# One input product, one output product and a row product for the direct term of a state-space layer

**Trace summary.** How to read it: one execution, slowest core, us unless ns; L and a number is a source line. 1 busy time by engine, 2 the same in 40 slices (tenths; PEclk the granted TensorE clock), 3 DMA queues, 4 the chain that set the end, 5 groups by cost and what they waited for, 6 DMA issues and landing times.

```text
span 563.4 us, 9232 instructions
## 1 busy us (share of the span) xinstructions
PE 525.9 (93%) x3004; PEld 378.2 (67%) x3004; DVE 385.5 (68%) x614; ACT 298.6 (53%) x508; POOL 161.6 (29%) x348
## 2 busy tenths in 40 slices
PE   3678999999999999999998899899999979999996
PEld 3366555455654566545643588698988968898986
DVE  2367777767779776777776446977778896646443
ACT  1222667657567665677677545345424743354442
POOL 3026573301003000474831045405142163031200
PEclk9989999789999999999999999999999989999999
DMA  8964446523344432444202320000000000101011
GB/s 209 311 100 67 83 69 124 102 40 52 64 76 68 66 50 47 73 77 77 38 2 76 101 106 1 1 2 0 0 0 1 1 0 2 39 0 37 1 37 38
DMA packets 20898, 31.55 MB, mean 56 GB/s; under 512 B 5440, under 2 KB 11328, under 8 KB 20096
## 3 DMA queue, kind: packets, MB, share of 16 engines
q1 hardware_dynamic: 20864, 31.12, 26.5%
HBM read 11.83 MB, written 2.10 MB: 25 GB/s over the span
## 4 chain that ended last, share of the span: by engine, by line
PE 76%; DVE 11%; ACT 4%; issue 3%; DMA 2%; SPq 1%; POOL 1%; DVEq 0%; ACTq 0%; POOLq 0%
PE bank L1252 50%; PE banks L1252 22%; DVE STK L1076 3%; DMA WRAW<-in_wqkv 2%; PE banks L368 2%; PE bank L1325 1%; DVE XH L361 1%; DVE STAT L343 1%; ACT STK L956 1%; DVE MX L1069 1%; DVE XN L376 1%; ACT PT L887 1%; DVE X L1200 1%; ACT PT L949 1%; SPq L452 1%
## 5 line engine op out<-in xcount | busy, mean ns | idle before, releaser
L1252 PE MATMUL bank<-STK 128*128 128x256 f32 (+1 forms) x1024 | 214.4, 325 | 5.1 <-ACT PT L887 2.8
L1252 PEld LDWEIGHTS bank<-STK 128*128 128x128 f32 (+1 forms) x1024 | 146.5, 191 | 71.1 <-ACT PT L887 49.6
L887 ACT ACTIVATE PT<-bank 128x512 f32<-128x512 f32 x256 | 148.1, 596 | 64.8 <-PE bank L1252 55.4
L1069 DVE TENSOR_REDUCE MX<-banks 128x2 f32<-128x1024 f32 x128 | 154.9, 1218 | 32.7 <-PE banks L1252 32.0
L1252 PE MATMUL banks<-XN,STK 128*128 128x512 f32 x384 | 101.6, 403 | 0.7 <-ACT STK L956 0.4
L1076 DVE TENSOR_TENSOR STK<-PT,STK 128x512 fp32r<-128x512 f32 (+1 forms) x68 | 57.1, 843 | 63.3 <-ACT STK L956 63.2
L949 ACT ACTIVATE PT<-banks,VEC_SB 128x512 f32<-128x512 f32 x64 | 44.1, 689 | 98.7 <-PE banks L1252 96.6
L1252 PE MATMUL banks<-STK 65*128 65x512 f32 x256 | 83.1, 407 | 2.6 <-DMA STK<-SRCK 2.0
L1252 PEld LDWEIGHTS banks<-XN,STK 128*128 128x128 f32 x384 | 69.2, 191 | 16.9 <-ACT STK L956 3.9
L1252 PE MATMUL bank<-PT,AO 128*32 128x512 f32 x512 | 69.9, 619 | 0.0
L1252 PEld LDWEIGHTS banks<-STK 65*128 65x128 f32 x256 | 49.1, 195 | 9.8 <-issue 2.3
(11 more groups left out here) (128 smaller groups left out, 538.5 us busy)
## 6 DMA issues: line engine op xcount, KB each, us to landing
STK<-SRCQ SPq DMA_DIRECT2D x128, 64.0 KB, 2.3
STK<-SRCK SPq DMA_DIRECT2D x128, 64.0 KB, 2.3
PT<-in_wmod SPq DMA_DIRECT2D x1, 2560.0 KB, 13.9
X<-in_x SPq DMA_DIRECT2D x4, 512.0 KB, 13.8
WRAW<-in_w SPq DMA_DIRECT2D x2, 1024.0 KB, 4.9
PT<-in_w SPq DMA_DIRECT2D x2, 1024.0 KB, 7.7
out_y<-X SPq DMA_DIRECT2D x8, 256.0 KB, 2.1
WRAW<-in_wqkv SPq DMA_DIRECT2D x1, 768.0 KB, 10.2
```

Source lines behind the costliest of these rows:

```text
L887: a.activation(PTV[:, kt, j, :], bank[4 + j % 2], ACT.Exp, scale=SCALE).then_inc(exp_done, 1)
L1069: v.reduce_max(MX[:, (s // 4) % 2, s % 4, 2 * half:2 * half + 2], PS1[:, 2 * half:2 * half + 2, :], AX_X).then_inc(s1_free, 1)
L1252: return nc.tensor.matmul(out_, lhsT, rhs, start=start, stop=stop, skip_group_check=True)
```

**Timings so far.**

- time, median of 3 runs: 567.21 us (564.96 to 573.38)
- span of the profiled execution: 563.4 us, within the times of the runs
- TensorE busy: 525.9 us (93%)
- VectorE busy: 385.5 us (68%)
- ScalarE busy: 298.6 us (53%)
- GpSimd busy: 161.6 us (29%)

**Computes.**

```python
def _s5(u, Lam_re, Lam_im, B_re, B_im, C_re, C_im, D_diag, log_step):
    Lam = Lam_re + 1j * Lam_im
    Lam_bar = jnp.exp(Lam * jnp.exp(log_step))
    B_bar = ((Lam_bar - 1.0) / Lam)[:, None] * (B_re + 1j * B_im)
    Bu = jnp.einsum('bld,pd->blp', u, B_bar)
    xs = scan over l of  xs[l] = Lam_bar * xs[l-1] + Bu[l]
    return 2.0 * jnp.einsum('blp,dp->bld', xs, C_re + 1j * C_im).real + D_diag * u

y_mod = _ln(y) * (1 + scale_a[:, None]) + shift_a[:, None]
y = y + gate_a[:, None] * _s5(y_mod, ...)
y_mod = (_ln(y) * (1 + scale_c[:, None]) + shift_c[:, None]) * (1 + scale_ff[:, None]) + shift_ff[:, None]
h = gelu(y_mod @ W1 + b1)
return y + gate_ff[:, None] * (h @ W2 + b2)
```

**Modification.** The two input products (real and rotated) become one: `T2` is made from the first product with its two halves of 64 partitions exchanged, in two instructions of 64 partitions, and the sign goes into the sine table. The two output products become one of `CYC - CYS`, where `CYS` exchanges the halves again. The direct term leaves TensorE: two rows for each batch (`D_diag * gate * (1 + scale)` and `D_diag * gate * shift`) are stored to DRAM, read back broadcast to all partitions, and GpSimd multiplies the normalised input by the first and adds product and second row to `x`.

```diff
@@ SyncE
+            sp.wait_ge(direct_ready, 1)
+            sp.dma_start(direct.rearrange("w b (k p) -> p (w b k)", p=P),
+                         DIRECT[:, :, :, :].rearrange("p w b k -> p (w b k)"),
+                         allow_slow_non_contiguous=True).then_inc(s_direct_out, 16)
...
+            sp.wait_ge(ffn["w2_lo"], W_CHUNKS)
+            sp.wait_ge(s_direct_out, 16)
+            sp.dma_start(WRAW[:, :], direct.rearrange("w b n -> (w b n)").partition_broadcast(P))\
+                .then_inc(s_direct_in, 16)
@@ GpSimd
             def gated_weights(j):
-                for i in range(2):
-                    g.tensor_tensor(WGF[:, i, :], WC[:, i, :],
-                                    GATE_A[:, bass.ds(j, 1), :].rearrange("p a n -> p (a n)"),
-                                    ALU.mult).then_inc(s5["wgf"], 1)
-                for k in range(KT):
-                    g.tensor_tensor(DGF[:, k, :], IDENT[:, :], DG[:, k, bass.ds(j, 1)].to_broadcast([P, P]),
-                                    ALU.mult).then_inc(s5["wgf"], 1)
+                g.tensor_tensor(WGF, WC, GATE_A[:, bass.ds(j, 1), :].rearrange("p a n -> p (a n)"), ALU.mult)\
+                    .then_inc(s5["wgf"], 1)
+
+            def direct_row(w, j):
+                return DROWS[:, w, bass.ds(j, 1), :].to_broadcast([P, TT, D])
+
+            def direct_product(f, j):
+                alone(pool, ln_xhat, norm_s5(f) + 1)
+                g.tensor_tensor(XHD, XH[:, :, :], direct_row(0, j), ALU.mult).then_inc(s5["xhd"], 1)
+
+            def direct_sum(j):
+                alone(pool, s5["xhd"], j + 1)
+                g.tensor_tensor(x_batch(j), x_batch(j), XHD, ALU.add).then_inc(s5["xhd_added"], 1)
+                alone(pool, s5["xhd_added"], j + 1)
+                g.tensor_tensor(x_batch(j), x_batch(j), direct_row(1, j), ALU.add).then_inc(s5["x_direct"], 1)
...
                     gated_weights(f - 1)
+                    direct_product(f, f - 1)
...
                 if isinstance(f, int) and f == 0:
                     pool.wait_ge(misc_free, ALL_TURNS)
                     state_inputs()
+                    pool.wait_ge(s_direct_in, 16)
                 if with_s5:
-                    alone(pool, s5["t2"], f)
+                    alone(pool, s5["t2"], 2 * f)
                     g.tensor_tensor(ROT, T1, T2, ALU.add).then_inc(s5["rot"], 1)
+                    direct_sum(f - 1)
@@ ScalarE
                     if with_s5 and ft == 3:
-                        act.wait_ge(s5["wgf"], 4 * j + 4)
-                        a.activation(WG[:, 0, :, :], WGF[:, :, :], ACT.Copy).then_inc(s5["wg_hi"], 1)
-                        a.activation(DGP[:, 0, :, :], DGF[:, :, :], ACT.Copy).then_inc(s5["wg_hi"], 1)
+                        act.wait_ge(s5["wgf"], j + 1)
+                        a.activation(WG[:, 0, :], WGF, ACT.Copy).then_inc(s5["wg_hi"], 1)
                     if with_s5 and ft == 5:
-                        for m in range(2):
-                            act.wait_ge(s5["cyf"], 2 * j + (m + 1))
-                            a.activation(CYP[:, m, 0, :], CYF[:, m, :], ACT.Copy).then_inc(s5["cy_hi"], 1)
+                        act.wait_ge(s5["xs"], j + 1)
+                        a.activation(CYP[:, 0, :], ROT, ACT.Copy).then_inc(s5["cy_hi"], 1)
@@ VectorE
                 if ft == 4:
-                    dve.wait_ge(s5["bu_full"], 2 * j + 1)
+                    dve.wait_ge(s5["bu_full"], j + 1)
                     v.tensor_tensor(T1, bank[S5_BANK], TAB_C, ALU.mult).then_inc(s5["t1"], 1)
-                    dve.wait_ge(s5["bu_full"], 2 * j + 2)
-                    v.tensor_tensor(T2, bank[S5_BANK + 1], TAB_S, ALU.mult).then_inc(s5["t2"], 1)
-                    dve.wait_ge(s5["wg_hi"], 2 * j + 2)
-                    lo_of(WG[:, 1, :, :], WGF[:, :, :], WG[:, 0, :, :]).then_inc(s5["wg_lo"], 1)
-                    lo_of(DGP[:, 1, :, :], DGF[:, :, :], DGP[:, 0, :, :]).then_inc(s5["wg_lo"], 1)
+                    for to, of in ((slice(0, NS), slice(NS, P)), (slice(NS, P), slice(0, NS))):
+                        v.tensor_tensor(T2[to, :], bank[S5_BANK][of, :], TAB_S[of, :], ALU.mult)\
+                            .then_inc(s5["t2"], 1)
+                    dve.wait_ge(s5["wg_hi"], j + 1)
+                    lo_of(WG[:, 1, :], WGF, WG[:, 0, :]).then_inc(s5["wg_lo"], 1)
                 if ft == 5:
...
-                    v.tensor_tensor(CYF[:, 0, :], STATE, TAB_C, ALU.mult).then_inc(s5["cyf"], 1)
-                    v.tensor_tensor(CYF[:, 1, :], STATE, TAB_S, ALU.mult).then_inc(s5["cyf"], 1)
+                    v.tensor_tensor(CYC, STATE, TAB_C, ALU.mult).then_inc(s5["cyc"], 1)
+                    for to, of in ((slice(0, NS), slice(NS, P)), (slice(NS, P), slice(0, NS))):
+                        v.tensor_tensor(CYS[to, :], STATE[of, :], TAB_S[of, :], ALU.mult).then_inc(s5["cys"], 1)
+                    dve.wait_ge(s5["cyc"], j + 1)
+                    dve.wait_ge(s5["cys"], 2 * j + 2)
+                    v.tensor_tensor(ROT, CYC, CYS, ALU.subtract).then_inc(s5["xs"], 1)
                 if ft == 6:
-                    for m in range(2):
-                        dve.wait_ge(s5["cy_hi"], 2 * j + (m + 1))
-                        lo_of(CYP[:, m, 1, :], CYF[:, m, :], CYP[:, m, 0, :]).then_inc(s5["cy_lo"], 1)
+                    dve.wait_ge(s5["cy_hi"], j + 1)
+                    lo_of(CYP[:, 1, :], ROT, CYP[:, 0, :]).then_inc(s5["cy_lo"], 1)
...
                     if with_s5 and ft == 3:
+                        dve.wait_ge(s5["xhd"], f)
...
                 if with_s5:
                     j = f - 1
+                    dve.wait_ge(s5["x_direct"], j + 1)
@@ TensorE
-                for m in range(2):
-                    parts(bank[S5_BANK + m], [(lambda p, k=k: WB[:, p, 2 * m + k, :], lambda q, k=k: XN2[:, k, q, :])
-                                              for k in range(KT)]).then_inc(s5["bu_full"], 1)
+                parts(bank[S5_BANK], [(lambda p, k=k: WB[:, p, k, :], lambda q, k=k: XN2[:, k, q, :])
+                                      for k in range(KT)]).then_inc(s5["bu_full"], 1)
...
                 for tt in range(TT):
                     at, into = slice(tt * P, (tt + 1) * P), bank[S5_BANK + tt // 2]
                     c0 = D * (tt % 2)
-                    parts(into[:, c0:c0 + D], [(lambda p, m=m: CYP[:, m, p, at], lambda q, m=m: WG[:, q, m, :])
-                                               for m in range(2)], stop=False)
-                    for k in range(KT):
-                        op = parts(into[:, c0 + k * P:c0 + (k + 1) * P],
-                                   [(lambda p: XN2[:, k, p, at], lambda q: DGP[:, q, k, :])],
-                                   start=False, stop=k == KT - 1)
+                    op = parts(into[:, c0:c0 + D], [(lambda p: CYP[:, p, at], lambda q: WG[:, q, :])])
```

More of the change, by code:

```diff
@@ L134, in cond_seq_kernel @@
 def cond_seq_kernel(nc, x, vecs, cond, wmod, bgate, wqkv, bv, wo, bo, w1_0, w2_0, b2_0,
-                    b_st, b_sw, c_st, c_sw, w1_1, w2_1, b2_1, out):
+                    b_st, b_sw, c_st, w1_1, w2_1, b2_1, direct, out):
     ctx = ExitStack()
@@ L168, in cond_seq_kernel @@
         DG = sb("DG", [P, KT, B])
+        DIRECT = sb("DIRECT", [P, 2, B, KT])
         STAT = sb("STAT", [P, TT, 6])
@@ L199, in cond_seq_kernel @@
         HF = PT[:, 2048:3072].rearrange("p (s t) -> p s t", s=2)
-        CYF = PT[:, 3072:4096].rearrange("p (m t) -> p m t", m=2)
+        CYC, CYS = PT[:, 3072:3584], PT[:, 3584:4096]
         TMP = PT[:, 3072:4096].rearrange("p (a t n) -> p a t n", a=2, t=2)
@@ L203, in cond_seq_kernel @@
         RAW2 = PT[:, 6144:8192]
-        CYP, XN2 = SRCK, SRCQ
+        CYP, XN2 = SRCK[:, 0, :, :], SRCQ
         TAB_C, TAB_S = AO[:, 0:512], AO[:, 512:1024]
-        B_ST, B_SW, C_ST, C_SW = (AO[:, 1024 + 256 * i:1280 + 256 * i] for i in range(4))
+        B_ST, B_SW, C_ST = (AO[:, 1024 + 256 * i:1280 + 256 * i] for i in range(3))
         B2_0, B2_1, GB2 = (AO[:, 2048 + 256 * i:2304 + 256 * i] for i in range(3))
[L208 to L215, removed]
+        BB, WC, WGF, BBT = (AO[:, 3072 + 256 * i:3328 + 256 * i] for i in range(4))
+        XHD = AO[:, 4096:5120].rearrange("p (t n) -> p t n", t=TT)
+        WB = WQ[:, 0:512].rearrange("p (s k n) -> p s k n", s=2, k=KT)
+        WG = WQ[:, 512:1024].rearrange("p (s n) -> p s n", s=2)
+        DROWS = WRAW[:, :].rearrange("p (w b n) -> p w b n", w=2, b=B)
         PS = [ctx.enter_context(nc.psum_tensor(f"bank{i}", [P, 512], F32)) for i in range(4, 8)]
@@ L287, in cond_seq_kernel @@
         s5 = {n: sem(f"{n}_s5") for n in
-              ("t_full", "xnf", "xn_hi", "xn_ready", "bu_full", "t1", "t2", "rot", "scan", "cyf", "cy_hi", "cy_lo",
-               "wgf", "wg_hi", "wg_lo", "out_full", "out_free", "bb_t", "bbt", "wb_hi", "wb_lo")}
+              ("t_full", "xnf", "xn_hi", "xn_ready", "bu_full", "t1", "t2", "rot", "scan", "cyc", "cys", "xs", "cy_hi",
```

(53 more changed lines are left out.)

**Predicted.** TensorE set the pace in frames 1 to 4, but VectorE would limit the gain: 2 of 5.5 us saved remain in each of four frames, some 8 us, so 567 - 8 = 559 us, range 546 to 573 us.

**Effect.** Slower: a run takes 2.7% more time than it did.

The kernel after takes 578.89 us (median of 4 runs, 577.49 to 582.40), the kernel before 570.3 us beside it: 1.027 of the time before, with a 95% interval of 1.0206 to 1.0333. It is slower. The profiled execution has a span of 578.3 us.

What follows compares the result with a forecast made beforehand.

Steps and rivals of the forecast that it cites:

- TensorE is relieved of 5.5 us in each of four frames: Closing block and input product of a frame: 4.13 + 1.39 us less TensorE work, a 27.7 us frame if nothing else binds.
- Each pass stops VectorE for half of 2.24 us, so 1.1 us: GpSimd's three new passes per frame: each costs VectorE half the 2.24 us a subtraction spent beside GpSimd's 1024-element sum.
- VectorE's sum sets the frame: Frames 1 to 4: VectorE needs 27.3 + 3 x 1.1 = 30.7 us, with its waits for other engines 31.3 us.
- the 27.3 us without the passes: VectorE's work in a frame before pass holds: 26.8 us busy, with three instructions added and two taken away.
- The other side: All three passes stop VectorE 2.24 us each: 34.0 us plus 2 us waits per frame, 578 us; slower by over 2%: 0.17.

**Why the prediction was wrong.**

It forecast 559 us, little change; 578.89 us were measured, above the range. **The main cause is that GpSimd's three new passes hold VectorE up at the places where TensorE waits for it: the two sums read on-chip memory beside the scan, and the product pushes the output bias, which reads it too, onto a cast.** With nothing but these three passes left out, the changed kernel took 552.83 us, 0.97 of the time before; with them 1.027. A frame below is the stretch from the first scan to the second, 33.26 us before and 36.74 us after.

- *TensorE is relieved of 5.5 us in each of four frames.* Right: with the passes left out its busy time in a frame fell from 33.05 to 27.90 us, that is by 5.15 us, and the frame from 33.26 to 29.01 us.
- *Each pass stops VectorE for half of 2.24 us, so 1.1 us.* Too small: VectorE is busy for 30.88 us of a frame with the passes and 25.39 without, so 5.5 us for three, 1.8 us each on average. The scan alone went from 1.21 to 3.42 us. With fills of the same length in place of the passes, which read nothing, the scan took 1.21 us and the kernel 555.06 us.
- *VectorE's sum sets the frame: 30.7 us of work and little waiting, so 31.3 us.* This is the step that failed. The work came out as forecast, 30.88 us, and that by luck: the 27.3 us without the passes were 1.9 us too many (25.39), which made up for the price of a pass. But the frame took 36.74 us. The held instructions that count are not spread over VectorE's load. They are links of the chain that ends in TensorE's next matmul: the sums meet the scan, and ScalarE, which takes its instructions in order, waits for the scan's result before the next activation; the product pushes the output bias onto a cast that the input product waits for. TensorE stood still for 4.16 and 2.03 us in the frame, where the kernel without passes waits for 0.9 us at the first place and not at the second.
- *No term for the clock.* The sum counted no time for a slower TensorE. After the wait of 4.16 us TensorE's granted clock was 0.50 for 3 us, the lower level of 1.2 GHz, and its next 24 matmuls took 4.41 us instead of 3.14. Of the 7.7 us between the two frames (36.74 - 29.01) about 5.2 us are more standing still (6.27 against 1.11 us) and 2.6 us the same matmuls run slowly (busy 30.47 against 27.90 us).
- *The other side, three full stops and a frame of 36 us, 578 us in all.* It gave the measured time, by luck. Its sum of stops (6.7 us) and its work without them (27.3 us) were too large, and it had no term for the clock; the errors cancelled. Nor did four frames grow by 2.7 us each: the three from the first scan to the fourth grew by 3.5, 1.5 and 1.2 us, and 8.8 of the 14.9 us between the two profiled executions lie ahead of the first scan and behind the last. Full stops were still nearer to the 1.8 us of a pass than half stops, so this side deserved more than 0.17.

The ScalarE wait behind the scan, in the kernel after and in the kernel without the passes:

```profile
376.65 0.63 ACT L991 ACTIVATE SRCK<-PT 128x512 fp32r<-128x512 f32 x1 [8.22 <-DVE PT L1204]
```

```profile
404.84 0.63 ACT L991 ACTIVATE SRCK<-PT 128x512 fp32r<-128x512 f32 x1 [4.98 <-DVE PT L1204]
```

And the clock in the kernel after, in three stretches around the end of TensorE's wait at 379.22 us (the granted clock stands behind the busy times of the five engines):

```profile
376.00:379.00 3.00, 0.00 (x0) 0.00 (x0) 1.15 (x2) 2.35 (x5) 0.00 (x0) 0.95 0.00 0
379.00:382.00 3.00, 2.78 (x13) 2.79 (x14) 2.93 (x7) 1.94 (x4) 0.00 (x0) 0.50 0.01 3
382.00:385.00 3.00, 3.00 (x26) 3.00 (x26) 2.27 (x5) 0.00 (x0) 0.00 (x0) 0.98 0.00 0
```

The longer chain behind the scan (halves exchanged and a subtraction, ahead of ScalarE's copy) was a rival and plays a smaller part. The kernel with one input and one output product, but the direct term on TensorE, took 568.87 us, 0.997 of before: TensorE's work fell by 2.5 us a frame and about 2 us of waits came in its place. The kernel with the direct term alone moved to GpSimd, and all four products kept, took 577.18 us (1.014 of before, with an interval that just reaches 1), with a frame of 36.74 us like that of the whole change. In the last S5 frame the chain does cost: with the passes left out TensorE still waited for 3.31 us there, against 0.81 us before, and the 24 matmuls behind the wait took 5.49 us against 3.50. So the 8.02 us of that wait in the kernel after are not the passes' alone. What the store of the rows and their reading back cost was not tried by itself; the kernel without passes still holds both and has the lowest median of all.

**What to carry to other kernels.**

Work given to an engine that looks idle is not free where, as here, that engine and the busy one read on-chip memory at the same time. In the profile the held instruction shows as busy and long (3.42 us for a scan of 1.2), not as waiting, so compare the length of each instruction with its undisturbed length and look at what GpSimd did beside it. Then price the hold by the chain it stands on, not by the engine's load: here two or three microseconds on the link that TensorE waits for cost that much, and often a slow clock behind it.

**What was not expected of the hardware.**

TensorE can pay for a pause twice. In the kernel after its granted clock was 0.50 for about 3 us after a pause of 4.16 us, and 24 matmuls cost 1.3 us more; after 2.03 us of standing still the next two groups, 6 and 12 matmuls, took 2.00 and 2.76 us where the kernel without passes took 1.67 and 1.60. The Trainium skill, page "TensorE: Matmul & The Clock Gate", section "What's actually happening", knows two states, 1.2 and 2.4 GHz, and the granted 0.50 agrees. Not every pause has this price: in the same execution the same group of 6 matmuls ran at a granted clock of 1.00 after 2.11 and after 2.73 us of standing still.

```profile
435.06 1.62 PE L1277 MATMUL bank<-SRCQ,WQ 128*128 128x512 f32 x6 [2.11 <-DVE SRCQ L376]
...
475.31 1.63 PE L1277 MATMUL bank<-SRCQ,WQ 128*128 128x512 f32 x6 [2.73 <-DVE SRCQ L376]
```

A diagonal product of 24 matmuls of 128 columns is dear for its size: in the kernel with the direct term back on TensorE the S5 output block took 410.22 - 406.16 = 4.06 us, while the twelve matmuls of 256 columns that remain without it took 1.44 us (411.82 - 410.38 in the kernel without passes). So each narrow one took 109 ns, against 120 ns for one twice as wide.
